# Values projected in four column blocks into the non-zero blocks, gate logits with tokens on partitions, last context rows turned once

### Which function is being tuned?

```python
x = x + cross_attention(layernorm(x), ctx, ctx)         # one head, 257 keys per sequence
x = x + self_attention(layernorm(x))                    # 16 heads, causal, rope on q and k
#   v = xn2 @ Wv.T + bv ;  y = softmax(q k / 4) v ;  out = y @ Wo.T + bo
x = x + moe(layernorm(x))                               # gates = softmax(xn3 @ gate_W), top 2 of 8
```

### What was edited?

The bias of the values is taken out of the values and put into the output bias once (bv times Wo added to bo). The value projection now has 128 tokens in four strips of 32 and four sets of heads: 32 matmuls with 32 tokens each, of 64 strided weight columns, write each strip of heads to its own partitions, and ScalarE copies four strips into the blocks, which are zeroed once. The four-fold copy, the eight transposes back and the two masked writes of VectorE are gone. The gate logits are made with the tokens as stationary operand, so that their copy and transpose are gone. The last context row of all 64 sequences is turned once at the start instead of once in each slot.

```diff
             def values(b):
                 act.wait_ge(s["v_ps"], b.count())
-                for k in range(DC):
-                    last = nc.scalar.activation(
-                        vT[:, k], sa[1][:, k * P:(k + 1) * P].rearrange("p (b t) -> p b t", b=GB).unsqueeze(2).broadcast_to([P, GB, HQ, T]),
-                        ACT.Identity, bias=b_cols[:, 2, k:k + 1])
-                last.then_inc(s["vT_ready"], 1)
+                for r in range(HQ):
+                    rows = slice(r * T, (r + 1) * T)
+                    last = nc.scalar.copy(v_heads[rows, :, :, r, 0:DH].rearrange("p b c w -> p (b c) w"),
+                                          sa[1][rows, 0:D].rearrange("p (n w) -> p n w", w=DH))
+                last.then_inc(s["v_heads_ready"], 1)
...
-            def value_heads(b, n):
-                dve.wait_ge(s["vrep_ps"], b.count(1) * 2 + (n + 1))
-                nc.vector.tensor_tensor(
-                    v_heads[:, 2 * n:2 * n + 2, :, :, 0:DH].rearrange("p b c h w -> p (b c) h w"),
-                    sa[1][:].rearrange("p (c h w) -> p c h w", h=HQ, w=DH),
-                    vhead_mask.unsqueeze(1).unsqueeze(3).broadcast_to([P, 2 * H // HQ, HQ, DH]), ALU.mult).then_inc(s["v_heads_ready"], 1)
...
-                wait(pe, s["v_heads_ready"], b.count(1) * 2)
-                project(sa[1], 0, w_v, xn2T).then_inc(s["v_ps"], 1)
+                wait(pe, s["v_heads_ready"], b.count(1))
+                for j in range(GB):
+                    for k in range(DC):
+                        for r in range(HQ):
+                            own_heads = w_v[:, k].rearrange("p (c r w) -> p c r w", r=HQ, w=DH)[:, :, r]
+                            last = mm(sa[1][T * r:T * r + T, j * HQ * DH:(j + 1) * HQ * DH], xn2T[:, k, T * j:T * j + T], own_heads,
+                                      start=(k == 0), stop=(k == DC - 1), tile_position=(0, T * r))
+                last.then_inc(s["v_ps"], 1)
...
-                    last = mm(gp[0:E, 2 * P:3 * P], gate_w[:, k], xn3T[:, k], start=(k == 0), stop=(k == DC - 1))
-                last.then_inc(s["logitsT_ps"], 1)
-
-            def logits(c):
-                wait_apart(pe, s["logitsT_ready"], c.count(), pe_passed)
-                nc.tensor.transpose(gp[:, 3 * P:3 * P + E], logitsT[:], ident[0:E, 0:E]).then_inc(s["logits_ps"], 1)
+                    last = mm(gp[:, 3 * P:3 * P + E], xn3T[:, k], gate_w[:, k], start=(k == 0), stop=(k == DC - 1))
+                last.then_inc(s["logits_ps"], 1)
...
-            def spread_values(b, n):
-                if n == 0:
-                    pe.wait_ge(s["vT_ready"], b.count())
-                else:
-                    pe.wait_ge(s["v_heads_ready"], b.count(1) * 2 + 1)
-                for j in range(2):
-                    for k in range(DC):
-                        last = nc.tensor.transpose(sa[1][:, j * D + k * P:j * D + (k + 1) * P],
-                                                   vT[:, k, 2 * n + j].rearrange("p r t -> p (r t)"), ident)
-                last.then_inc(s["vrep_ps"], 1)
...
             def turned_last(g):
-                act.wait_ge(s["turned"], g.count(1) * 5 + 5)
+                if isinstance(g.i, int) and g.index() == 0:
+                    act.wait_ge(s["last_ps"], 1)
+                    nc.scalar.copy(last_keysT[:], gp[:, 0:DC * B].rearrange("p (c b) -> p c b", c=DC)).then_inc(s["last_ready"], 1)
+                    act.wait_ge(s["last_ready"], 1)
                 nc.scalar.copy(ctxT[:, g.p, :, :, S - 1],
-                               turn[0][:, 0:2 * P].rearrange("p (c b t) -> p b c t", c=DC, b=GB)[:, :, :, 0]).then_inc(s["ctxT_ready"], 1)
+                               last_keysT[:, :, bass.ds(g.index() * GB, GB)].rearrange("p c b -> p b c")).then_inc(s["ctxT_ready"], 1)
...
+            sp.dma_start(last_keys[:], ctx[:, S - 1]).then_inc(xb_in, 16)
...
+            nc.vector.memset(v_heads[:], 0.0).then_inc(s["v_heads_zero"], 1)
```

More of the change, by code:

```diff
@@ L211, in perceiver_layer @@
         vhead_mask = cst[:, C_VHEAD:C_VHEAD + HQ]
+        last_keys = sb("last_keys", [B, D])
+        last_keysT = sb("last_keysT", [P, DC, B])
         causal = cst[:, C_CAUSAL:C_CAUSAL + T]
@@ L259, in perceiver_layer @@
         kT = sb("kT", [P, DC, P])
-        vT = sb("vT", [P, DC, GB, HQ, T])
         k_heads = sb("k_heads", [P, DC, GB, HC * T])
@@ L277, in perceiver_layer @@
         gate_w = sb("gate_w", [P, DC, E])
-        logitsT = sb("logitsT", [E, P])
         logit_bias = sb("logit_bias", [P, 1])
@@ L344, in perceiver_layer @@
                  "mix_ps mix_ready mixT_ps mixT_ready xv_ps x1_ready "
-                 "stats2 mv2 eps2 rstd2 xn2_ready xn2T_ps xn2T_ready x1_bo_ready qk_ps v_ps qT_ready kT_ready vT_ready "
-                 "k_heads0 k_heads1 k_heads2 vrep_ps v_heads_ready att_ps att_masked att_max_ready att_sub_ready att_exp_ready "
+                 "stats2 mv2 eps2 rstd2 xn2_ready xn2T_ps xn2T_ready x1_bo_ready qk_ps v_ps qT_ready kT_ready bvo_ps bo_ready last_ps last_ready "
+                 "k_heads0 k_heads1 k_heads2 v_heads_ready att_ps att_masked att_max_ready att_sub_ready att_exp_ready "
                  "att_scale_ready attT_ps attT_ready y_ps y_ready yT_ps yT_ready o_ps x2_ready "
                  "stats3 mv3 eps3 rstd3 xn3_ready x3_ready "
-                 "xn3T_ps xn3T_ready logitsT_ps logitsT_ready logits_ps logit_bias_ready gate_exp_ready "
-                 "gate_recip gates_ready top_gates_ready top_index top_expert_ready chosen_ready routed_ready "
+                 "xn3T_ps xn3T_ready logits_ps logit_bias_ready gate_exp_ready "
+                 "gate_recip gates_ready top_gates_ready top_index top_expert_ready chosen_ready routed_ready v_heads_zero "
                  "routed_sum rank_ps places_ready place_ready place_slot_ready top_sum_ready top_recip row_ready token_ready "
@@ L511, in residual2 @@
             def residual2(a):
+                if isinstance(a.i, int) and a.index() == 0:
+                    pool.wait_ge(s["bo_ready"], 1)
                 pool.wait_ge(s["x1_ready"], a.count())
@@ L577, in turned @@
             def turned(g, b):
-                act.wait_ge(s["turned"], g.count(1) * 5 + (b + 1))
+                act.wait_ge(s["turned"], g.count(1) * GB + (b + 1))
                 nc.scalar.copy(ctxT[:, g.p, b, :, 0:S - 1], turn[b % 2][:].rearrange("p (c k) -> p c k", c=DC)).then_inc(s["ctxT_ready"], 1)
             def turned_last(g):
-                act.wait_ge(s["turned"], g.count(1) * 5 + 5)
+                if isinstance(g.i, int) and g.index() == 0:
+                    act.wait_ge(s["last_ps"], 1)
+                    nc.scalar.copy(last_keysT[:], gp[:, 0:DC * B].rearrange("p (c b) -> p c b", c=DC)).then_inc(s["last_ready"], 1)
+                    act.wait_ge(s["last_ready"], 1)
                 nc.scalar.copy(ctxT[:, g.p, :, :, S - 1],
-                               turn[0][:, 0:2 * P].rearrange("p (c b t) -> p b c t", c=DC, b=GB)[:, :, :, 0]).then_inc(s["ctxT_ready"], 1)
+                               last_keysT[:, :, bass.ds(g.index() * GB, GB)].rearrange("p c b -> p b c")).then_inc(s["ctxT_ready"], 1)
             for b in range(GB):
@@ L608, in values @@
             def values(b):
-                if isinstance(b.i, int) and b.index() == 0:
-                    act.wait_ge(sw_in, 16 * 8)
                 act.wait_ge(s["v_ps"], b.count())
-                for k in range(DC):
-                    last = nc.scalar.activation(
-                        vT[:, k], sa[1][:, k * P:(k + 1) * P].rearrange("p (b t) -> p b t", b=GB).unsqueeze(2).broadcast_to([P, GB, HQ, T]),
-                        ACT.Identity, bias=b_cols[:, 2, k:k + 1])
-                last.then_inc(s["vT_ready"], 1)
+                for r in range(HQ):
[3 more added lines that the diff above has]
+                last.then_inc(s["v_heads_ready"], 1)
             def key_heads(b):
@@ L692, in _ @@
             dve.wait_ge(consts_in, 16)
+            nc.vector.memset(v_heads[:], 0.0).then_inc(s["v_heads_zero"], 1)
+            dve.wait_ge(s["v_heads_zero"], 1)
             nc.vector.tensor_copy(v_heads[:, :, :, :, DH].rearrange("p b c h -> p (b c) h"),
-                                  vhead_mask.unsqueeze(1).broadcast_to([P, GB * H // HQ, HQ]))
+                                  vhead_mask.unsqueeze(1).broadcast_to([P, GB * H // HQ, HQ])).then_inc(s["v_heads_zero"], 1)
             def norm(g, n, src):
@@ L823, in key_heads @@
                     head_mask.unsqueeze(1).unsqueeze(3).broadcast_to([P, GB, HC, T]), ALU.mult).then_inc(s["k_heads0"], 1)
-            def logits_rows(c):
-                dve.wait_ge(s["logitsT_ps"], c.count())
-                nc.vector.tensor_copy(logitsT[:], gp[0:E, 2 * P:3 * P]).then_inc(s["logitsT_ready"], 1)
             def cross_largest(a):
@@ L871, in cross_end @@
                 dve.wait_ge(s["recip1"], a.count())
+                if isinstance(a.i, int) and a.index() == 0:
+                    dve.wait_ge(s["bvo_ps"], 1)
```

(25 more changed lines are left out.)

### What does the profiler show before the change?

The page is one execution under the profiler, slowest core; times in us unless marked ns, Lnnn a source line. Parts: engine busy times, 40 slices in busy tenths (PEclk is TensorE's granted clock), DMA queues, the critical chain, the costliest instruction groups (busy, mean ns, idle before and its releaser), DMA issues.

```text
span 485.4 us, 11678 instructions
## 1 busy us (share of the span) xinstructions
PE 412.4 (85%) x3793; PEld 347.4 (72%) x3794; DVE 296.5 (61%) x983; ACT 232.2 (48%) x520; POOL 211.8 (44%) x296
## 2 busy tenths in 40 slices
PE   7779999799999999999999742699999999999900
PEld 6567777677767776777686531589999999999800
DVE  1156888698888888988998865033334343434336
ACT  1345665465566555655564410155555555555300
POOL 1033534644654465445644543325445554555210
PEclk9899999899999999999999975699999999999955
DMA  8854326315433553255330200112222222222169
GB/s 253 181 162 137 90 103 176 115 61 163 162 95 89 151 173 106 68 162 162 108 91 32 68 12 11 44 34 77 72 71 69 71 71 76 66 68 79 41 214 326
DMA packets 48111, 52.29 MB, mean 108 GB/s; under 512 B 15617, under 2 KB 35329, under 8 KB 48065
## 3 DMA queue, kind: packets, MB, share of 16 engines
q1 hardware_dynamic: 41136, 39.53, 27.8%
q0 software_dynamic: 4768, 10.28, 6.8%
q10 hardware_dynamic: 2176, 2.10, 1.3%
HBM read 42.40 MB, written 9.74 MB: 107 GB/s over the span
## 4 chain that ended last, share of the span: by engine, by line
PE 51%; DVE 24%; DMA 12%; issue 7%; POOL 3%; ACT 1%; ACTq 1%; SPq 1%; DVEq 0%; POOLq 0%
PE xa L1213 15%; PE sa L1046 8%; PE gp L1225 7%; PE sa L1225 7%; DMA slots<-slot_row,place_slot 6%; DVE xn L705 4%; DVE k_heads L820 3%; PE xa L1105 3%; PE sa L992 3%; PE sa L1179 3%; DVE v_heads L842 3%; DMA w<-choice_rows 2%; DVE slot_row L785 2%; DVE xn_bk L717 2%; PE turn L992 2%
## 5 line engine op out<-in xcount | busy, mean ns | idle before, releaser
L1213 PEld LDWEIGHTS xa<-ctxT,k_heads 128*128 128x128 f32 x624 | 77.3, 195 | 3.6 <-issue 1.7
L1213 PE MATMUL xa<-ctxT,k_heads 128*128 128x128 f32 x624 | 77.8, 279 | 1.1 <-ACT ctxT L675 1.1
L557 POOL DMA_INDIRECT choice_rows<-exp_scaled,ids x39 | 38.3, 983 | 67.1 <-DVE exp_scaled L973 67.1
L961 DVE TENSOR_TENSOR ctxT<-xa,b_cols 128x512 f32<-128x512 f32 x39 | 27.0, 691 | 51.1 <-PE xa L1213 51.1
L580 ACT COPY ctxT<-turn 128x512 f32<-128x512 f32 x64 | 36.0, 588 | 29.3 <-PE turn L1015 28.9
L671 ACT COPY k_heads<-w 128x1024 f32 x39 | 40.7, 1045 | 14.2 <-DVE table L950 9.1
L543 POOL DMA_INDIRECT ctxT<-normed_rows,ids x39 | 37.5, 962 | 17.8 <-issue 11.6
L675 ACT COPY ctxT<-turn 128x256 f32<-128x256 f32 x39 | 14.5, 372 | 57.6 <-PE turn L992 52.1
L485 POOL TENSOR_TENSOR var_eps<-mean_var,eps 128x1 f32<-128x1 f32 x48 | 9.0, 187 | 74.9 <-DVE mean_var L701 74.9
L1015 PE MATMUL turn<-cst,ctx_in 128*128 128x128 f32 x256 | 38.1, 285 | 2.2 <-DMA ctx_last<-in_ctx 2.2
L528 POOL DMA_INDIRECT slots<-slot_row,place_slot x32 | 32.3, 1009 | 14.0 <-issue 7.1
(11 more groups left out here) (158 smaller groups left out, 939.3 us busy)
## 6 DMA issues: line engine op xcount, KB each, us to landing
ctx_in<-in_ctx SPq DMA_DIRECT2D x16, 1024.0 KB
w<-in_W SPq DMA_DIRECT2D x16, 512.0 KB, 8.6
x_in<-in_x SPq DMA_DIRECT2D x16, 128.0 KB, 2.1
ctx_last<-in_ctx SPq DMA_DIRECT2D x16, 128.0 KB
normed_rows<-xn SPq DMA_DIRECT2D x16, 128.0 KB, 1.7
w<-choice_rows SPq DMA_DIRECT2D x8, 256.0 KB, 7.3
w<-choice_rows ACTq DMA_DIRECT2D x8, 256.0 KB, 8.4
out<-x SPq DMA_DIRECT2D x8, 256.0 KB, 6.0
```

The costliest lines, as they stand in the source:

```text
L557: nc.gpsimd.indirect_dma_start(out=choice_rows, out_offset=bass.IndirectOffsetOnAxis(ap=ids[:, t.slot, 2:3], axis=0), in_=exp_scaled[:, t. ...
L961: nc.vector.tensor_tensor(hid[:, t.pair].unsqueeze(1), xa[t.pair][:].rearrange("p (e c n) -> p e c n", e=1, c=HID // P), b1_cols[:, bass.d ...
L1213: last = mm(xa[t.pair][:, m * P:(m + 1) * P], w1_now[:, t.pair, k, m * P:(m + 1) * P], xgT[:, t.pair, k], start=(k == 0), stop=(k == DC - 1))
```

### How fast was the old version?

| | before |
|---|---|
| median of 3 runs | 490.53 us (490.05 to 491.08) |
| profiled execution | 487.34 us |
| span in the trace | 485.4 us |
| TensorE busy | 412.4 us, 85% |
| VectorE busy | 296.5 us, 61% |
| ScalarE busy | 232.2 us, 48% |
| GpSimd busy | 211.8 us, 44% |

### What was predicted before the run?

Bound by one 16.1 us chain per slot, TensorE then VectorE, in 16 groups; 0.35 us more per slot, about 5.5 us in all, plus some tenths at the start, gave 495.5 us, 8 times in 10 between 487.5 and 501.

### Faster or slower?

The kernel now needs 1.7% more time.

The changed kernel takes 500.28 us (median of 4 runs, 495.47 to 501.33) against 490.77 us on the same chip: a ratio of 1.0172, with an interval of 1.013 to 1.0215. It is slower. A ratio leaves out any execution more than 1.5% above the fastest of its kernel.

A forecast was written before the change was run, and what follows sets the result against it.

The forecast's parts named there:

- +0.35 us in each of 16: Steady pipeline slots: each grows by 0.2 to 0.6 us, likeliest 0.35, times 16 about 5.5 us.
- The transpose of the gate logits: TensorE's half of the slot chain: this transpose leaves the chain, saving 0.16 us.
- The value projection: TensorE's half of the slot chain: v grows from 0.89 us to an estimated 1.4 to 1.7 us.
- the forecast 0.35 to 0.65: TensorE's half of the slot chain, before the residual: net growth of +0.35 to +0.65 us.
- ScalarE's four copies of the value strips: ScalarE before its half of k_heads: the copies take 1.2 to 1.5 us, making the scores 0.3 to 0.8 us later.
- the gain from VectorE's lost work: VectorE loses two masked writes of 0.60 us or a little more; the first just makes up for TensorE's delay.
- The second masked write: VectorE: its removal gives nothing back, since slot_row (0.82 us) behind it seems to wait for GpSimd's subtraction.
- The extra load and the zeroing at the start: Start of the kernel: loading the last rows and zeroing cost some tenths of a us.
- the removed transposes: TensorE: the saved transposes are off the chain, with no gain counted for them.

### Why was the prediction right and where it was wrong?

The time fell into the range and on the forecast side: 495.5 us was forecast, 487.5 to 501, and 500.28 was measured (496.58 in a second set of runs on another chip). The place was wrong, and that the number came out near is luck. I had put all of the loss into the slots of the steady pipeline, +0.35 us in each of 16; they lose nothing, and the loss stands at the two ends, which I had put at some tenths. The sum itself was loose too: 490.53 and 5.5 and some tenths make about 496.3, not 495.5.

**The main cause.** The changed kernel is slower because TensorE's clock falls sooner where the pipeline drains, now that transposes which had kept TensorE busy there are gone: the drain grew by 3.06 us, and 2.50 of them came back with 16 transposes that compute nothing. The steady slots gain nothing that could pay for it, because ScalarE's new copies stand ahead of a step that the scores wait for; with only that order changed the ratio falls from 1.0152 to 1.0006. With both kernels traced on one chip, a steady slot, from one group's transposes of xn2 (the normed input of self-attention) to the next group's, takes 16.11 us in each. The span grows by 6.6 us: 3.06 in the drain, from the transposes of xn2 of the last group but one to those of the last group (0.82) and from there to the last residual of self-attention (2.24); 2.51 at the start (0.71 to the first transposes of xn2, 1.80 in the second slot); 0.86 in the 13 slots between, 0.17 behind. The medians of the two kernels lie 7.9 us apart, of which 0.7 fall outside the span, for a reason that no run shows.

The drain is shown by experiment. There the removed transposes leave TensorE with less to do, and its granted clock is 0.50, the lower of its two levels (1.2 GHz), for all of 275 to 280 us, where the kernel before keeps 1.00 until 285. With transposes of the identity (filler) in the last four slots the two stretches return to 14.94 and 17.80 us (before: 14.74 and 17.98), and the ratio falls from 1.0152 to 1.0083, which is 0.0069 of 489 us, 3.4 us. With just the 16 transposes that the old values had had there, most of it returns too: 14.94 and 18.34 us, 1.0098. The two stretches together repeat from trace to trace: 32.16 to 32.72 us in three traces with the old transposes, 35.78 to 35.84 in three of the changed kernel without them (once with the loading of the last rows put back) and 37.33 in a fourth, an unusually long execution, 32.70 and 32.74 in two with the filler in the last four slots. The Trainium skill, page "TensorE: Matmul & The Clock Gate", part 1, says that the lower clock is the default and that activity of the engine releases it; the two fillers agree.

At the start, the second slot of the changed kernel runs its first 3 us or so at the lower clock, 1.94 us for the cross scores instead of 1.08. The two rows, of the kernel before and of the changed kernel (start us, us, engine, line, operation):

```profile
34.89 1.08 PE L1105 MATMUL xa<-ctxT,qkT 128*32 128x257 f32 x16
```

```profile
35.85 1.94 PE L1104 MATMUL xa<-ctxT,qkT 128*32 128x257 f32 x16
```

Where the clock was full the slot took 15.11 us instead of 16.61 to 16.71 (15.11 and 15.12 with filler in the first slot, but 15.11 in two traces without it as well, in one of them with the last rows put back); so about 1.5 of the 1.80 us is the clock, and the remaining 0.3 would fit the chain through ScalarE below. That the change makes the clock fall here, and not the execution, is not shown. The 0.71 us to the first transposes is close to the 0.87 us that the one product of bv with Wo takes in the chain of the first slot, but that was not undone alone, and without filler in the first slot the first transposes of the changed start come anywhere from 33.88 to 35.53 us.

**Step by step.**

- The transpose of the gate logits was to leave the chain: right; the scores now follow the transposes of xn2 directly.
- The value projection was to grow from 0.89 us to between 1.4 and 1.7: too high. It takes 1.07. I had scaled up the weight loads of the attention mix, 0.68 us for 32; 64 of these take 0.94 and the matmuls overlap them. But the output projection behind it takes 1.06 instead of 0.88, which I had not seen coming. From the transposes of xn2 to the residual of self-attention it is 5.81 us against 5.62, 0.2 more, below the forecast 0.35 to 0.65.
- ScalarE's four copies of the value strips, 1.2 to 1.5 us, were to hold up k_heads (the keys spread by head) and so the scores by 0.3 to 0.8 us: right. The strips take 1.52 us, and the scores start 7.94 us after the transposes of xn2 instead of 7.52. Letting ScalarE do k_heads first and the strips after, and nothing else, shortens the slot from 16.11 to 15.63 us and the ratio from 1.0152 to 1.0006. So this order is where the gain from VectorE's lost work stayed in the steady slots. It has a share in the drain too, which takes 33.96 us with the new order, between the 32.72 of the kernel before and the 35.78 of the changed one.
- The second masked write was to give nothing back, because slot_row, a small write of VectorE behind it, waits for GpSimd's subtraction: half right, and it decided the slot. From the masked scores to the next transposes of xn2 it is 7.05 us instead of 7.48. With the write gone, slot_row (0.22 us instead of 0.82) and two more small writes are done within 0.2 us of the subtraction's start; only the token count is left, takes 0.97 us, and ends 0.02 us after the subtraction, as slot_row had ended 0.03 after it. That gives back 0.4 us, which cancels the 0.4 us of the late scores: zero, where I had +0.35. The rows of a slot before (the transposes of xn2, the scores, their masking, the next transposes):

```profile
178.10 0.44 PE L992 MATMUL sa<-cst,xn 128*128 128x128 f32 x2 [0.52 <-DVE xn L705]
...
185.62 1.07 PE L1152 MATMUL sa<-k_heads,qT 128*32 128x256 f32 x16
...
186.75 0.69 DVE L849 TENSOR_TENSOR att<-sa,cst 128x512 f32<-128x512 f32 x1
...
194.23 0.44 PE L992 MATMUL sa<-cst,xn 128*128 128x128 f32 x2 [0.52 <-DVE xn L705]
```

And of the changed kernel:

```profile
181.43 0.44 PE L990 MATMUL sa<-cst,xn 128*128 128x128 f32 x2 [0.57 <-DVE xn L711]
...
189.37 1.07 PE L1144 MATMUL sa<-k_heads,qT 128*32 128x256 f32 x16 [0.19 <-ACT k_heads L627]
...
190.49 0.69 DVE L843 TENSOR_TENSOR att<-sa,cst 128x512 f32<-128x512 f32 x1 [0.61 <-PE sa L1144]
...
197.54 0.44 PE L990 MATMUL sa<-cst,xn 128*128 128x128 f32 x2 [0.58 <-DVE xn L711]
```

- The extra load and the zeroing at the start were to cost some tenths, and the removed transposes, being off the chain, nothing: this is the step that failed. I took the granted clock for a constant and never asked what TensorE would do in the slots that have no next group to turn. There the drain lost 3.06 us, of which 2.50 came back with 16 transposes that compute nothing.

**What stays open.** Transposes that compute nothing at the start (1.0072) and at the end (1.0083) each bring the ratio down, and both together also only to 1.0072: by the traces the sum should be more, so the times show the drain's share only where the start has none. With the loading of the last context rows put back the kernel took 492.75 us, 1.0069, no less of a gain, though its drain stayed as slow (35.84 us); its second slot ran at full clock. Those rows alone cost nothing in the old kernel (488.07 us, 0.9988). Whether they take part in the clock's fall at the start, or it is chance which second slots catch it, is not settled. With them, and without filler there, the second slot was slow in three traces (16.61 to 16.71 us) and not in two (15.11, and 13.98 with ScalarE's order changed).

### What carries over to other kernels?

Work that is off the critical path may still hold TensorE's clock up (here 16 transposes in the drain); before taking it out, look at the slots where the pipeline fills and drains and ask what else TensorE has to do there. Where an engine works in a fixed order, put the step that another engine waits for first, and the step that nobody needs until the next round behind it: here that order alone was worth 0.48 us a slot. And one trace of the kernel before is one draw: its start came 4 us early, which would have been charged to the change.

### What was not expected of the hardware?

- ScalarE's copy of a strip of 32 partitions and 256 columns takes 372 ns, as long as its copy of 128 partitions and 256 columns (372 ns for probsT). Four strips cost four full copies, 1.52 us.
- The 64 passes of the value projection, 64 columns each on strips of 32, take 1.07 us: 17 ns from one to the next.
- The four-column token count takes 0.97 us beside GpSimd's subtraction and 0.17 us without it. The Trainium skill, page "SBUF — State Buffer", section "Who interferes with whom", says that a VectorE operation in a mode with two ports and a GpSimd operation exclude each other for a whole instruction; the ends in the traces (193.21 and 193.19 us) agree, but no run here took the subtraction away.
